# Other orders on all engines between the last pairs of a scan attention and the second block of the MLP behind it

### What does this kernel compute?

```python
def step(state, inp):                                    # one head: 8 x 8 state
    r_t, k_t, v_t, w_t = inp
    state = state * jnp.exp(w_t)[..., None] + k_t[..., None] * v_t[..., None, :]
    return (state, jnp.einsum('bhkv,bhv->bhk', state, r_t))
...
mu = out.mean(axis=-1, keepdims=True)
var = out.var(axis=-1, keepdims=True)
out = (out - mu) / jnp.sqrt(var + GN_EPS)
out = out * gn_weight.reshape(H, DH) + gn_bias.reshape(H, DH)
return jnp.einsum('btd,ed->bte', out * g, out_w)
...
x = x + ga * _L0_attn_ref(h, ...)
h = _layernorm(x, axis=-1) * (1 + cb) + sb
x = x + gb * _L0_ffn_ref(h, w_gate, w_up, w_down)

def _L0_ffn_ref(x, w_gate, w_up, w_down):                # fp4_linear rounds x and w
    h = jax.nn.silu(fp4_linear(x, w_gate)) * fp4_linear(x, w_up)
    return fp4_linear(h, w_down)
```

### What does the change do?

The steps stay the same and move within each engine's list. Block 0 is centred (turn_x) in group 25 instead of 29, squared and normalised by ScalarE and GpSimd in groups 26 and 27, and the spread of r in group 28, which overwrites the same banks, waits for its xhat. The turns of the following blocks, the tail gate of block 5, the residual of block 5, the guess of block 6, the table load for Silu and the norms of blocks 2 and 3 change places with their neighbours.

```diff
@@ -672,8 +672,6 @@
         def wait_read(eng, g):
             eng.wait_ge(s_pread if on_pool(g) else s_read, nth(g))
 
-        READS = nth(NG - NQ)
-
         level, half = sb("level", [P, P]), sb("half", [P, TILES])
         ss, nrstd = sb("ss", [P, 2, TILES]), sb("nrstd", [P, 2, TILES])
         within = lambda n, o, w: inp[n][:, o:o + w]
@@ -795,14 +793,17 @@
                             tail_norm(j - 2)
                         if j + 1 < NB:
                             lower_parts(j + 1)
-                    if q == 2 and j >= 2:
+                        if j == NB - 1:
+                            tail_gate(j - 2)
+                    if q == 2 and 2 <= j < NB - 1:
                         tail_gate(j - 2)
                     if q == 3 and j >= 1:
                         newton_error(j - 1)
-                norm_rstd(0)
+                    if g == NG - NQ - 2:
+                        norm_rstd(0)
+                norm_rstd(1)
                 read(NG - 2)
                 newton_error(NB - 2)
-                norm_rstd(1)
                 read(NG - 1)
                 newton_step(NB - 2)
                 tail_norm(NB - 2)
@@ -838,6 +839,8 @@
                         return
                     if nth(g) > 1:
                         pe.wait_ge(s_read, nth(g) - 1)
+                    if g == NG - NQ:
+                        pe.wait_ge(f_xhat, 1)
                     spread(R, 1, g).then_inc(s_rb, 1)
 
                 def gather(g):
@@ -875,7 +878,7 @@
                 def turn_x(j):
                     if j == 0:
                         pe.wait_ge(f_level, 1)
-                        pe.wait_ge(s_read, READS)
+                        pe.wait_ge(s_read, nth(NG - 2 * NQ))
                     else:
                         pe.wait_ge(f_xhat, j)
                     pe.wait_ge(s_X, j + 1)
@@ -889,6 +892,8 @@
                         pe.wait_ge(f_hqT, j - 1)
                     if j:
                         pe.wait_ge(f_h, j)
+                    else:
+                        pe.wait_ge(s_read, nth(NG - NQ))
                     for t in range(TILES):
                         last = pe.transpose(XH[:, col(t)], xhat[:, col(t)], k["ident"][:])
                     last.then_inc(f_xht, 1)
@@ -960,26 +965,26 @@
                         tail_variance(j - 1)
                     if q == 3 and j >= 2:
                         tail_out(j - 2)
+                    if g == NG - NQ - 3:
+                        turn_x(0)
                     if g == NG - 3:
-                        turn_x(0)
-                    if g == NG - 2:
                         turn_xhat(0)
                         turn_x(1)
                 turn_h(0)
                 gather(NG - 2)
                 turn_xhat(1)
+                turn_x(2)
+                turn_h(1)
                 tail_turn(NB - 1)
                 gather(NG - 1)
                 turn_hq(0)
-                turn_h(1)
                 gate_up(0, 0)
-                turn_x(2)
-                gate_up(0, 1)
                 tail_variance(NB - 1)
                 turn_xhat(2)
+                turn_x(3)
+                gate_up(0, 1)
                 turn_hq(1)
                 turn_h(2)
-                turn_x(3)
                 for j in range(NB + 1):
                     if j + 1 < NB:
                         gate_up(j + 1, 0)
@@ -1097,8 +1102,8 @@
                     if q == 0 and j >= 3:
                         tail_residual(j - 3)
                 h_divided(0)
+                tail_residual(NB - 3)
                 h_rounded(0)
-                tail_residual(NB - 3)
                 h_divided(1)
                 h_rounded(1)
                 hidden(0, 0)
@@ -1238,42 +1243,46 @@
                             weight(j - 2)
                         keep_x(j - 1)
                         keep_sum(j - 1)
+                    if g == NG - NQ - 2:
+                        squares(0)
+                    if g == NG - NQ - 1:
+                        normalise(0)
                     if q == 3 and j >= 1:
                         guess(j - 1)
                         factor(j - 1)
-                squares(0)
-                normalise(0)
-                guess(NB - 2)
                 modulate(0)
                 squares(1)
+                guess(NB - 2)
+                normalise(1)
                 factor(NB - 2)
-                act.preload_act_table(ACT.Silu)
                 magnitude_h(0)
-                normalise(1)
                 modulate(1)
+                squares(2)
                 keep_x(NB - 1)
                 copy_hq(0)
                 keep_sum(NB - 1)
+                act.preload_act_table(ACT.Silu)
                 magnitude_h(1)
                 silu(0, 0)
-                squares(2)
                 weight(NB - 2)
                 normalise(2)
+                modulate(2)
+                squares(3)
                 silu(0, 1)
-                modulate(2)
                 copy_hq(1)
                 act.preload_act_table_set("natural_log_exp_and_others")
                 guess(NB - 1)
                 act.preload_act_table(ACT.Silu)
-                squares(3)
                 magnitude_h(2)
-                normalise(3)
-                factor(NB - 1)
                 for j in range(NB + 1):
                     if j < NB:
                         magnitude(j)
+                    if j == 0:
+                        factor(NB - 1)
                     if j + 1 < NB:
                         silu(j + 1, 0)
+                    if j == 0:
+                        normalise(3)
                     if j + 3 < NB:
                         modulate(j + 3)
                     if j == 0:
```

### What did one profiled run look like?

How to read it: one execution, slowest core, us unless ns; L and a number is a source line. 1 busy time by engine, 2 the same in 40 slices (tenths; PEclk the granted TensorE clock), 3 DMA queues, 4 the chain that set the end, 5 groups by cost and what they waited for, 6 DMA issues and landing times. The chain is left out here.

```text
span 770.0 us, 9494 instructions
## 1 busy us (share of the span) xinstructions
PE 583.6 (76%) x2437; PEld 369.7 (48%) x2438; DVE 583.0 (76%) x1024; ACT 334.7 (43%) x736; POOL 290.6 (38%) x265
## 2 busy tenths in 40 slices
PE   3377676998998657877756899986787994999950
PEld 3122223554554334544433344432673663999950
DVE  7489966999997569899865999994788452655535
ACT  2245552344545474554323455542453212555530
POOL 5144334699987231010001100100323771666640
PEclk9999996999999889999977999997556996999985
DMA  6195006434441000000006448000100112323217
GB/s 163 55 175 88 12 0 210 131 97 121 123 135 57 0 2 0 1 1 1 0 1 201 146 131 259 0 0 27 43 13 1 52 52 66 102 73 102 74 38 218
DMA packets 69934, 57.26 MB, mean 74 GB/s; under 512 B 7328, under 2 KB 59008, under 8 KB 69888
## 3 DMA queue, kind: packets, MB, share of 16 engines
q1 hardware_dynamic: 50480, 43.02, 19.1%
q10 hardware_dynamic: 16336, 7.39, 5.3%
q0 software_dynamic: 3072, 6.31, 2.5%
HBM read 38.83 MB, written 14.73 MB: 70 GB/s over the span
## 5 line engine op out<-in xcount | busy, mean ns | idle before, releaser
L2017 POOL DMA_INDIRECT routed_rows_dram<-s_o,s_token x64 | 61.3, 958 | 47.2 <-issue 29.3
L1018 DVE TENSOR_TENSOR_SCAN s_state<-arena,psum 128x1024 f32<-128x1024 f32 x32 | 73.1, 2284 | 0.8
L169 POOL TENSOR_TENSOR s_n_rstd<-s_n_ve,s_n_half 128x4 f32<-128x4 f32 x24 | 25.9, 1078 | 116.3 <-DVE s_n_ve L165 116.3
L1930 PE MATMUL psum<-s_xT,s_w 128*128 128x128 f32 x512 | 69.6, 280 | 0.1
L849 PE MATMUL psum<-s_prod,centre 128*128 128x512 f32 x128 | 65.4, 636 | 0.1
L1930 PEld LDWEIGHTS psum<-s_xT,s_w 128*128 128x128 f32 x512 | 63.9, 196 | 0.5 <-DVE s_w L1992 0.5
L765 POOL TENSOR_TENSOR s_prod<-s_rs,s_state 128x1024 f32<-128x1024 f32 x24 | 56.9, 2370 | 16.2 <-DVE s_state L1018 15.1
L1406 PE MATMUL psum<-s_us,w_bc 128*128 128x512 f32 x128 | 59.0, 608 | 2.1 <-ACT s_th L1526 2.1
L623 PE MATMUL psum<-s_mixed,w 128*128 128x512 f32 x80 | 44.7, 693 | 16.1 <-DVE s_mixed L539 16.1
L827 PE MATMUL psum<-s_upper,pick 128*128 128x512 f32 x80 | 40.3, 504 | 14.6 <-DVE s_state L1018 8.1
L1992 DVE COPY s_w<-arena 128x512 f32 x64 | 27.4, 428 | 28.9 <-issue 27.5
(11 more groups left out here) (246 smaller groups left out, 1421.0 us busy)
## 6 DMA issues: line engine op xcount, KB each, us to landing
s_rs<-r_rows_dram SPq DMA_DIRECT2D x48, 256.0 KB, 3.6
s_xt<-sorted_rows_dram SPq DMA_DIRECT2D x8, 516.0 KB, 4.0
arena<-L_ffn_routed_gate_w_dram SPq DMA_DIRECT2D x8, 512.0 KB, 3.7
arena<-n_L_ffn_routed_up_w_dram SPq DMA_DIRECT2D x8, 512.0 KB, 4.6
arena<-L_ffn_routed_down_w_dram SPq DMA_DIRECT2D x16, 256.0 KB, 5.3
s_xs<-X SPq DMA_DIRECT2D x12, 256.0 KB, 2.4
sorted_rows_dram<-empty ACTq DMA_DIRECT2D x1, 2128.5 KB, 28.4
s_x<-in_L_attn_x_dram SPq DMA_DIRECT2D x8, 256.0 KB, 3.1
```

Source lines behind the costliest of these rows:

```text
L1018: dve.tensor_tensor_scan(flat(st[:, g % 3]), flat(decay[:, g // NQ % 2]), flat(V[g % 2]), 0.0, ALU.mult, ALU.add).then_inc(s_st, 1)
L1930: mm = pe.matmul(GU[n % 4][:, c * P:(c + 1) * P], w[:, n % 2, c * P:(c + 1) * P], xT[:, n % 2, :], start=True, stop=True)
L2017: pool.indirect_dma_start(routed_rows, bass.IndirectOffsetOnAxis(ap=token[:, g % 2, n % GROUP:n % GROUP + 1], axis=0), o[:, n % RING, :], ...
```

### How fast was the old version?

| | before |
|---|---|
| median of 3 runs | 770.08 us (769.26 to 770.24) |
| the profiled execution | 771.75 us, span 770.0 us |
| DVE (VectorE) busy | 583.0 us, 76% |
| PE (TensorE) busy | 583.6 us, 76% |
| ACT (ScalarE) busy | 334.7 us, 43% |
| POOL (GpSimd) busy | 290.6 us, 38% |
| last scan of the attention starts | 241.35 us |
| DVE busy in 212.0 to 230.0 us | 17.86 of 18.00 us |
| DVE busy in 243.6 to 256.2 us | 6.14 of 12.60 us |
| DVE busy in 256.2 to 272.2 us | 5.72 of 16.00 us |
| DVE busy in 288.0 to 304.0 us | 15.66 of 16.00 us |
| granted TensorE clock in 243.6 to 256.2 us | 0.80 of full speed |

### What was expected?

VectorE, with most work behind its waits after the last scan, was taken to bound the kernel, each wait microsecond counting fully; 2.5 + 4 - 0.5 + 2 = 8 us gave 762 us, range 758 to 767.

### Faster or slower?

Run time went down by 0.74%.

The changed kernel takes 764.42 us (median of 7 runs, 759.46 to 767.23) against 770.08 us (median of 7, 769.26 to 771.95). The ratio of the two is 0.9926, with a 95% interval of 0.9896 to 0.9955. In a later series the same pair gave 764.42 us (5 runs, 762.47 to 766.73) against 770.60 us, ratio 0.9927 (0.9902 to 0.9953). So it is faster by 0.7%. The runs of the changed kernel lie 7.8 and 4.3 us apart.

The account below looks back on a forecast made before the run.

Parts of the forecast that it names:

- The direction: Whole kernel: faster by over 0.2% at chance 0.90, within 0.2% at 0.05, slower at 0.05.
- the waits that go: VectorE behind the last scan: first wait (5.58 us) shortened, second (5.88 us) shrinking by about 4 us more.
- how the gain grows: Start of the MLP: 2.5 us earlier at turn_h(0), then about 6.5 at hidden(0, 0) and 6 at hidden(0, 1).
- its first: VectorE behind the last scan: having most work, a microsecond less of its waits is a microsecond less of the kernel.
- The turn of h for block 0: turn_h(0) at the attention's end: put at 246 us, 2.5 us earlier.
- the early power and normalise: Ahead of GpSimd's reads and the group norm's guess: about 2 us of delay down the group norm's chain.
- hidden(0, 0): First hidden product of the MLP's block 0: reached about 6.5 us earlier.
- the 4 us put on the second wait: VectorE's second wait: about 4 us shorter, as turn_h(1) no longer stands behind the last gathers.
- hidden(0, 1): Second hidden product of the MLP's block 0: reached about 6 us earlier.
- the squares and the norm of block 3 leaving the stretch: Stretch behind the last guess: squares(3) and normalise(3) leave it, about 1 us each, 2 us in the sum.
- the sum of 8 us: Gain of the whole kernel: 2.5 + 4 - 0.5 + 2 = 8 us, so 762 us.
- The way to the other side: Attention: block 5's guess and reads pushed back, scans starve 3 or more us each block; 773 us, slower 0.05.

### Why was the prediction right, and where its sum failed?

The forecast was 762 us, 758 to 767; measured were 764.4 us. The direction, the waits that go, and how the gain grows were right. The step that failed was its first: that a microsecond less of VectorE's waits behind the last scan is a microsecond less of the kernel. Two errors of opposite sign partly cancel, as below (the gain up to the second block was forecast 2.8 us too small, and the 4.1 to 6.8 us given back behind it were not forecast), so that the time came within 2.4 us of the forecast is in part luck.

- **The main cause.** VectorE reaches hidden(1, 0), the first hidden product of the MLP's block 1, 34.0 us after the start of the attention's last scan, where it was 44.8 us: 10.8 us sooner. Its waits on the way fall from 21.2 to 9.7 us. Between that point and the last residual of the MLP, 4.1 us of it is given back in one profile and 6.8 us in another (the distance to the last residual was 164.7 us and is 158.0 and 160.7 us), which leaves 6.7 and 3.9 us; the medians show 5.7. Part of the 10.8 us is itself the clock of TensorE: at the end of the attention it stays full, and four gather matmuls take 1.88 us where they took 3.58.
- **It takes both halves of the change.** With only the norm of block 0 moved into the attention the kernel took 770.8 us against 771.2: the first wait went from 5.58 to 3.10 us, the second stayed (5.83 us), since TensorE's turn of h for block 1 stood behind the last gather, and that behind a residual that VectorE kept for after its rounding, whose three instructions took 4.92 us in place of 2.65 beside GpSimd's work. With only the orders behind the last scan changed it took 770.9 and 769.7 us against 771.2 and 770.6: no gain that can be measured, although its two profiles reach hidden(1, 0) 7.9 and 6.2 us sooner. In one of them all of that was given back. The early norm adds 2.9 and 4.5 us to those (1.7 us of the 4.5 is the clock that differed between the two profiles), where alone it is worth 0.8.
- **What gives it back: TensorE's clock.** TensorE now stands idle for 7.32 us ahead of the turn of block 3 and 3.19 us ahead of the first down product (4.88 and 1.94 us before), and behind both the granted clock is halved. At the first place it was halved before as well, but VectorE did not wait for the slow products; now it waits 1.37 us. At the second it is new: the down product takes 5.49 us against 2.84, and VectorE's wait for hidden(2, 1), the second hidden product of block 2, is 5.76 us against 2.72. A third place, late in the MLP, differs from profile to profile: 3.80 us of wait in the changed kernel where before it was 2.15, with gate and up products of 1.38 us instead of 0.76. The three waits are 1.4, 3.0 and 1.7 us longer, 6.1 of the 6.8 us given back in that profile. In the other profile the first of them is nothing and the down product takes 4.21 us with a wait of 4.41, and 4.1 us are given back. With ten unused matmuls at the first two places the products there ran at the full clock (the down product 2.74 us), the first wait was gone and the second was 4.05 us, of which 1.6 are the unused matmuls' own overrun. The kernel took 763.0 us instead of 764.4 (on different chips; the ratios to before are 0.9882 and 0.9927), while the kernel before with seven did not move (770.3 against 771.2 us, ratio 0.9990, interval 0.9977 to 1.0002). That slow products lengthen these waits is shown by the rows; how many microseconds of the kernel the clock takes is not settled by these times, as the profile with the unused matmuls leads the better one of those without them only by the third place (2.09 against 3.81 us), where none of them stands.
- **A smaller part: GpSimd and VectorE.** The tail of the attention's last block now runs on GpSimd beside VectorE's rounding of the hidden layer. Two of VectorE's instructions there take 2.69 and 2.57 us instead of 1.61 and 1.62, where before one did. That is 1.1 us more, and it is in both profiles. With the three waits and 0.4 us that the last residual waits less, this accounts for the 6.8 us.
- **The terms.** The turn of h for block 0 was put 2.5 us earlier and came 3.6 us earlier (3.6 instead of 7.2 us after the last scan's start), although the early power and normalise held the second of GpSimd's reads behind them back by 2.3 us (about 2 was forecast). hidden(0, 0), the first hidden product of block 0, was put 6.5 us earlier and came 7.6, so the 4 us put on the second wait were right; hidden(0, 1), 6 and 6.6. What was expected of the squares and the norm of block 3 leaving the stretch, 2 us, was undersized: from hidden(0, 1) to hidden(1, 0) the way is 4.2 us shorter (10.8 instead of 14.9). The kernel before has three more waits there, which the forecast did not name: 0.23 us, 2.40 us for ScalarE's magnitude of block 2 and 2.15 us for the SiLU; after the change the first two are nothing and the third is 0.64 us. So the sum of 8 us was 2.8 too small up to there and had no term for what follows.
- **The way to the other side** did not come: the scans run on without a gap, 32 of them in 118.7 us before and after, though ScalarE's guess, a matmul of TensorE and three reads of GpSimd come 1.2 to 2.3 us later beside block 5's tail, counted from the last scan.

The scatter of the changed kernel (7.8 us over 7 runs, where the 7 of before beside them lie 2.7 us apart) has the same look: one kernel, with the late orders alone, showed the same products at 0.76 us and at 1.38 us in two executions that were 3.5 us apart. The Trainium skill, in "TensorE: Matmul & The Clock Gate", Part 1, says that the hardware judges TensorE's activity on a clock of its own that does not start with the kernel, so that the number of slow matmuls changes between executions. The two traces agree: 1.00 and 0.60 in the same stretch, 256 to 260 us, behind the same idle times of TensorE (1.11 and 1.27 us).

### What carries over to other kernels?

Where several engines take turns, a wait has more than one chain behind it: cut the ones that end second and third as well, for one alone may be worth next to nothing (0.8 us here, against 2.9 to 4.5 on top of the others). A reordering can leave TensorE idle for longer (7.32 and 3.19 us here, where it was 4.88 and 1.94), so look behind the last wait that was removed for matmuls that doubled in time, and profile more than once: one profile of the late orders alone showed 4.2 us of gain where the median of ten runs showed none. Count a saved microsecond as saved only at the end of the stage.

### What did the runs show of the hardware?

- Work that nobody uses can cost nothing, and perhaps gain: the changed kernel took 764.4 us without and 763.0 us with ten matmuls more, on different chips. They delayed the down product by 1.6 us where they overran the idle time, and it took 2.74 us in place of 5.49. Seven in the kernel before, whose down product already ran at 2.84 us, changed nothing.
- Nearly equal idle times had different outcomes. Behind 3.19 and 3.20 us the down product took 5.49 us, behind 3.06 us 4.36, behind 2.02 us 4.21, and behind 1.94 us in the kernel before 2.84 us. Behind the same 1.27 us, gate and up products of one kernel took 0.76 us in one execution and 1.38 us in another. So the idle time just ahead does not decide it alone.
- VectorE and GpSimd hold each other up. Timeline of VectorE and then of GpSimd in the second profile of the changed kernel:

```profile
275.73 2.69 DVE L230 SCALAR_TENSOR_TENSOR arena<-arena 128x1408 f32<-128x1408 f32 x1
278.46 1.62 DVE L233 SCALAR_TENSOR_TENSOR arena<-arena 128x1408 f32<-128x1408 f32 x1
280.11 2.57 DVE L237 TENSOR_TENSOR arena<-arena 128x1408 f32<-128x1408 f32 x1
...
293.99 1.61 DVE L230 SCALAR_TENSOR_TENSOR arena<-arena 128x1408 f32<-128x1408 f32 x1
```

```profile
275.67 1.27 POOL L778 TENSOR_TENSOR s_y<-s_osum,s_rstd 128x512 f32<-128x512 f32 x1
278.93 2.28 POOL L782 TENSOR_TENSOR s_y<-s_y,arena 128x512 f32<-128x512 f32 x1 [1.99 <-ACT s_y L1179]
```

The instruction that starts beside GpSimd's takes 2.69 us, the same one alone 1.61. GpSimd's next one, begun inside VectorE's, takes 2.28 us, where the median of its eight executions is 1.28. The Trainium skill, in "SBUF — State Buffer", section "SBUF: two separate sides", says that the two engines share a pair of ports by an exclusive lock, and that it also concerns VectorE's instructions with two inputs from SBUF. The rows agree: the added time, 1.08 us, is close to the 1.21 us that GpSimd still had to run when VectorE's began (275.67 + 1.27 - 275.73 = 1.21).
